# Second LayerNorm statistics on another tile of the four

**Profiler page.** How to read it: one execution, slowest core, us unless ns; L and a number is a source line. 1 busy time by engine, 2 the same in 40 slices (tenths; PEclk the granted TensorE clock), 3 DMA queues, 4 the chain that set the end, 5 groups by cost and what they waited for, 6 DMA issues and landing times.

```text
span 3466.9 us, 69292 instructions
## 1 busy us (share of the span) xinstructions
PE 3373.9 (97%) x27752; PEld 1516.5 (44%) x27752; DVE 3219.7 (93%) x3525; ACT 2652.9 (77%) x4946; POOL 811.9 (23%) x1045
## 2 busy tenths in 40 slices
PE   8989999999999999999999999999999999999998
PEld 4543333333333333333333333333333346677775
DVE  6778999999999999999999999999999949999997
ACT  5626888888888888888888888888888874444444
POOL 5830210101111001101010110011000016766665
PEclk9978999999999999999999999999999999999999
DMA  4531222222222122211122221122111112211110
GB/s 147 180 121 63 103 91 85 95 84 104 73 85 77 66 79 104 73 55 70 64 82 82 85 89 54 61 83 78 62 61 67 50 40 66 78 50 42 42 36 22
DMA packets 132973, 264.19 MB, mean 76 GB/s; under 512 B 30022, under 2 KB 84518, under 8 KB 114214
## 3 DMA queue, kind: packets, MB, share of 16 engines
q1 hardware_dynamic: 119520, 243.25, 19.9%
q10 hardware_dynamic: 13132, 16.52, 1.5%
HBM read 173.11 MB, written 84.93 MB: 74 GB/s over the span
## 4 chain that ended last, share of the span: by engine, by line
PE 83%; DVE 6%; ACT 4%; POOL 3%; issue 2%; DMA 1%; SPq 0%; ACTq 0%; POOLq 0%; DVEq 0%
PE ps L677 37%; PE ps L730 33%; PE ps L814 6%; PE ps L826 3%; ACT arena L941 2%; PE ps L740 1%; PE ps L717 1%; PE ps L648 1%; ACT arena L916 1%; POOL arena L1273 1%; PE ps L804 1%; DVE arena L1082 1%; POOL arena L1282 0%; DVE arena L1166 0%; DMA arena<-in_xT 0%
## 5 line engine op out<-in xcount | busy, mean ns | idle before, releaser
L1082 DVE TENSOR_REDUCE arena<-ps 128x1 f32<-128x1024 f32 x2048 | 2495.3, 1222 | 61.0 <-PE ps L677 44.9
L941 ACT ACTIVATE arena<-ps 128x512 f32<-128x512 f32 x4096 | 2222.0, 597 | 321.5 <-PE ps L717 236.5
L677 PE MATMUL ps<-kst,qst 48*128 48x512 f32 x4096 | 1518.9, 452 | 14.3 <-DVE arena L1082 12.3
L717 PE MATMUL ps<-qst,kst 51*128 51x512 f32 x4096 | 1497.8, 448 | 0.2
L730 PE MATMUL ps<-arena 128*32 128x256 f32 x16384 | 1309.9, 392 | 16.8 <-ACT arena L916 15.9
L677 PEld LDWEIGHTS ps<-kst,qst 48*128 48x128 f32 x4096 | 613.7, 188 | 871.9 <-DVE arena L1082 700.4
L730 PEld LDWEIGHTS ps<-arena 128*32 128x32 f32 x16384 | 326.3, 108 | 740.3 <-issue 409.0
L717 PEld LDWEIGHTS ps<-qst,kst 51*128 51x128 f32 x4096 | 608.4, 185 | 15.5 <-ACT arena L941 11.4
L1337 POOL TENSOR_TENSOR arena<-arena,ones 128x16 bf16<-128x16 f32 x64 | 14.2, 222 | 2305.1 <-DVE arena L1087 2305.1
L926 ACT ACTIVATE arena<-arena 128x256 f32<-128x256 f32 x64 | 32.7, 511 | 216.5 <-DVE arena L1179 216.5
L814 PE MATMUL ps<-wgT,arena 128*128 128x352 f32 x512 | 193.5, 460 | 0.3 <-DVE v_all L1232 0.3
(11 more groups left out here) (104 smaller groups left out, 2095.3 us busy)
## 6 DMA issues: line engine op xcount, KB each, us to landing
qk_parts<-arena SPq DMA_DIRECT2D x32, 1024.0 KB, 5.6
kst<-qk_parts SPq DMA_DIRECT2D x127, 256.0 KB
qst<-qk_parts SPq DMA_DIRECT2D x127, 256.0 KB
qk_whole<-arena SPq DMA_DIRECT2D x16, 1024.0 KB, 5.0
arena<-qk_whole SPq DMA_DIRECT2D x16, 1024.0 KB, 5.0
kst<-qk_parts SPq DMA_DIRECT2D x127, 128.0 KB
qst<-qk_parts SPq DMA_DIRECT2D x127, 128.0 KB
att<-arena SPq DMA_DIRECT2D x256, 34.0 KB
```

Of the source, the lines that this page charges most:

```text
L677: mm = nc.tensor.matmul(ps[:, i % S_BANKS, :], q[SROW:SROW + STACK, qt * P:(qt + 1) * P], k[SROW:SROW + STACK, kc * CHUNK:(kc + 1) * CHUNK ...
L717: nc.tensor.matmul(ps[:, bank_of_t(g.c, i), :], kst[g.u % 2][first:first + ROWS, kb * P:(kb + 1) * P], qst[g.u % 2][first:first + ROWS, qb ...
L941: nc.scalar.activation(pt[kb % 2][:, qb * CHUNK:(qb + 1) * CHUNK], ps[:, bank_of_t(g.c, i), :], ACT.Exp).then_inc(p_ready, 1)
L1082: nc.vector.tensor_reduce(mx[g.u % 2][:, i // 2, i % 2:i % 2 + 1], ps[:, bank:bank + 2, :].rearrange("p b t -> p (b t)"), AX.X, ALU.max).t ...
```

**Old kernel.**

| what | value |
|---|---|
| median of 3 runs | 3471.18 us (3470.55 to 3475.24) |
| profiled execution | 3468.84 us, span 3466.9 us |
| busy over the span | PE 97%, DVE 93%, ACT 77%, POOL 23% |
| 2900 to 3400 us, the last stage's even part | 52 tiles |
| 3000 to 3100 us | PE 94.54, DVE 93.27, ACT 42.15, POOL 71.24 us busy; granted clock 1.00 |

**Computes.**

```python
x = _layernorm(x + attention(x))         # q, k with rope, softmax, projection
gate = fp4_linear(x, w_gate)             # 256 -> 704
y = fp4_linear(x, w_up)
h = _silu(gate) * y
x = _layernorm(x + fp4_linear(h, w_down))   # 704 -> 256
# _layernorm: (x - mean) / sqrt(var + 1e-5) over the 256 columns
```

**Patch.** The second group's statistics are taken when tile 4k arrives, not 4k + 3: they cover tiles 4k - 3 to 4k, and tile 63 ends a last group of its own. `variance2` gets lag 11 in place of 10 and stands ahead of `quantise_xh` in VectorE's step; `inverse_root2` likewise on GpSimd, ahead of its rounding. `norm2` and `store_out` run one step later (lag 15), and the ring of second residuals has six buffers in place of five. GpSimd fills the second group's statistics with ones once, since the first group has only tile 0.

```diff
+LONG2 = 6
-def group_of(n):
-    return n if n.u == 3 else None
+def first_group(n):
+    return n.c // 4 if n.u == 3 else None
+def second_group(n):
+    if n.c == TILES - 1:
+        return TILES // 4
+    return n.c // 4 if n.u == 0 else None
+def second_group_with(n):
+    return (n.c + 3) // 4
...
-        y2_r = [take(C) for _ in range(LONG)]
+        y2_r = [take(C) for _ in range(LONG2)]
...
             def norm2(n):
-                act.wait_ge(ln2_step, n.quad(LN_STEPS, LN_STEPS))
+                act.wait_ge(ln2_step, LN_STEPS * second_group_with(n) + LN_STEPS)
...
-                (14, norm2), (14, store_out), (6, steady_x, 2), (8, steady_h), (7, lambda n: silu(n, 0)), (9, hT_out_of_psum),
+                (15, norm2), (15, store_out), (6, steady_x, 2), (8, steady_h), (7, lambda n: silu(n, 0)), (9, hT_out_of_psum),
...
             def residual2(n):
-                wait_after(dve, o_done, n.times(1, 1 - LONG))
+                wait_after(dve, o_done, n.times(1, 1 - LONG2))
...
-                (2, residual1, 6), (2, variance1, 4), (6, quantise_xh, 2), (8, quantise_last_h), (10, residual2),
-                (10, variance2), (7, silu_up), (8, late_sums)])
+                (2, residual1, 6), (2, variance1, 4), (11, variance2), (6, quantise_xh, 2), (8, quantise_last_h),
+                (10, residual2), (7, silu_up), (8, late_sums)])
...
+            nc.gpsimd.memset(bn[:, 4:8], 1.0)
...
-            run_straight(TILES, [(2, inverse_root1), (6, round_x), (8, round_h), (10, inverse_root2), (8, late_job)])
+            run_straight(TILES, [(2, inverse_root1), (11, inverse_root2), (6, round_x), (8, round_h), (8, late_job)])
```

More of the change, by code:

```diff
@@ L961, in norm2 @@
             def norm2(n):
-                act.wait_ge(ln2_step, n.quad(LN_STEPS, LN_STEPS))
+                act.wait_ge(ln2_step, LN_STEPS * second_group_with(n) + LN_STEPS)
                 wait_after(act, out_st[n.u], n.quad(16))
-                nc.scalar.activation(o_r[n.u], y2_r[n.c % LONG], ACT.Identity, bias=shift[:, 4 + n.u:5 + n.u],
+                nc.scalar.activation(o_r[n.u], y2_r[n.c % LONG2], ACT.Identity, bias=shift[:, 4 + n.u:5 + n.u],
                                      scale=rstd[:, 4 + n.u:5 + n.u]).then_inc(o_done, 1)
@@ L1096, in _, with variance @@
             invert_sums(At(0, G - 4))
-            def variance(n, cols, stats, stepped, refined):
-                e = group_of(n)
-                if not e:
+            def variance(n, group, cols, stats, stepped, refined):
+                if group is None:
                     return
-                at = lambda k: e.quad(VAR_STEPS, k)
+                at = lambda k: VAR_STEPS * group + k
                 g_bn, g_var, g_sums, g_d = bn[:, cols], var[:, cols], sums[:, cols], ln_d[:, cols]
-                dve.wait_ge(stats, e.times(1, 1))
-                wait_after(dve, refined, e.quad(LN_STEPS))
+                dve.wait_ge(stats, n.times(1, 1))
+                wait_after(dve, refined, LN_STEPS * group)
                 nc.vector.tensor_tensor(g_d, g_bn[:, :, 1], g_bn[:, :, 4], ALU.subtract).then_inc(stepped, 1)
@@ L1120, in variance1 @@
             def variance1(n):
-                variance(n, slice(0, 4), y_step, var1_step, ln1_step)
+                variance(n, first_group(n), slice(0, 4), y_step, var1_step, ln1_step)
             def variance2(n):
-                variance(n, slice(4, 8), y2_step, var2_step, ln2_step)
+                if n.c == 0:
+                    dve.wait_ge(b_const, 3)
+                variance(n, second_group(n), slice(4, 8), y2_step, var2_step, ln2_step)
             def residual1(n):
@@ L1134, in residual2 @@
                 dve.wait_ge(dn_psum, n.times(1, 1))
-                wait_after(dve, o_done, n.times(1, 1 - LONG))
-                nc.vector.tensor_tensor(y2_r[n.c % LONG], ps[:, 7, 0:C], x1_r[n.c % LONG], ALU.add).then_inc(y2_done, 1)
+                wait_after(dve, o_done, n.times(1, 1 - LONG2))
+                nc.vector.tensor_tensor(y2_r[n.c % LONG2], ps[:, 7, 0:C], x1_r[n.c % LONG], ALU.add).then_inc(y2_done, 1)
                 dve.wait_ge(y2_done, n.times(1, 1))
-                nc.vector.bn_stats(bn[:, 4 + n.u], y2_r[n.c % LONG]).then_inc(y2_step, 1)
+                nc.vector.bn_stats(bn[:, 4 + n.u], y2_r[n.c % LONG2]).then_inc(y2_step, 1)
             def blocks(a):
@@ L1379, in round_h, with inverse_root @@
                             n.times(2, hf + 1), hq_done, nb)
-            def inverse_root(n, cols, rooted, stepped, refined):
-                e = group_of(n)
-                if not e:
+            def inverse_root(n, group, cols, rooted, stepped, refined, normed, normed_before):
+                if group is None:
                     return
@@ L1389, in link @@
                     ins.then_inc(refined, 1)
-                    pool.wait_ge(refined, e.quad(LN_STEPS, k))
-                pool.wait_ge(stepped, e.quad(VAR_STEPS, VAR_STEPS))
+                    pool.wait_ge(refined, LN_STEPS * group + k)
+                pool.wait_ge(stepped, VAR_STEPS * group + VAR_STEPS)
                 nc.gpsimd.tensor_tensor(sd, var[:, cols], power[:, cols], ALU.pow).then_inc(rooted, 1)
-                pool.wait_ge(rooted, e.quad(1, 1))
+                pool.wait_ge(rooted, group + 1)
                 link(1, nc.gpsimd.tensor_tensor(u, sd, sd, ALU.mult))
@@ L1396, in inverse_root @@
                 link(3, nc.gpsimd.tensor_scalar(u, u, -0.5, 1.5, ALU.mult, ALU.add))
[L1397 to L1400, removed]
+                wait_after(pool, normed, normed_before)
                 link(4, nc.gpsimd.tensor_tensor(r, sd, u, ALU.mult))
@@ L1404, in inverse_root1 @@
             def inverse_root1(n):
-                inverse_root(n, slice(0, 4), root1_done, var1_step, ln1_step)
+                inverse_root(n, first_group(n), slice(0, 4), root1_done, var1_step, ln1_step, x1_done, n.c - 3)
             def inverse_root2(n):
-                inverse_root(n, slice(4, 8), root2_done, var2_step, ln2_step)
-            run_straight(TILES, [(2, inverse_root1), (6, round_x), (8, round_h), (10, inverse_root2), (8, late_job)])
+                inverse_root(n, second_group(n), slice(4, 8), root2_done, var2_step, ln2_step, o_done,
+                             n.c - 2 if n.c == TILES - 1 else n.c - 3)
+            run_straight(TILES, [(2, inverse_root1), (11, inverse_root2), (6, round_x), (8, round_h), (8, late_job)])
 def kernel(**inputs):
```

**Outcome.** The kernel needs nearly the same time, 0.23% less.

The changed kernel took 3459.93 us in the median of 12 runs (3456.94 to 3466.17), against 3469.92 us for the kernel before in its 12 (3463.79 to 3475.24): ratio 0.9977, 95% interval 0.9969 to 0.9985. By the ratio that is a gain of some 8 us, 5 to 11 by the interval; the medians differ by 10.0. The forecast was 3450 us, 21 under the 3471.18 measured until then. The profiled execution took 3458.09 us, span 3456.3 us.

What follows compares the result with a forecast made beforehand. TensorE and VectorE were taken to bound the last stage by turns. Some 20 us of TensorE's waits and about 1 us at the end were to come off the 3471.18 us measured until then: 3450 us, range 3443 to 3462.

Steps and rivals of the forecast that it cites:

- What bounds the stage: Last stage: TensorE sets the pace in plain steps of 9.07 us; around the 11.71 us step with both groups TensorE waits.
- The long step gets shorter: VectorE's step with both groups: taking out the second group's 2.25 us leaves some 9.46 us of 11.71.
- The size: Last stage: most of TensorE's waits expected as gain, some 20 us, with about 1 us more at the end.
- The ceiling: TensorE's waits for first residual and rounded x, 12.0 and 8.1 us over 500, about 25 us over the stage's 617.
- the waits for rounded x: TensorE waiting for GpSimd's rounded x around the step with both groups: 8.1 us over 500, counted in the gain's ceiling.
- VectorE's idle time of up to 0.9 us: Step two further on: idle time to take the group; at 2.25 us the step grows to about 10.4, near 1.2 almost fits.
- The end: End of the kernel: three tiles and not four stand behind the last group, about 1 us more gained.
- The way to a slower kernel: Early place delays quantisation, rounding and transpose by 2.25 us, 0.9 absorbed, long step gains nothing: 3492 us; chance of slower 0.03.

**Why the prediction was only half right.**

**What bounds the stage: right.** The prediction said that TensorE sets the pace of the plain steps, those of 9.07 us without statistics, and that VectorE holds it up around the long step with both groups. Before, TensorE waited 12.0 us there over 2900 to 3400 us for the first residual to free its bank; in the plain steps VectorE waits for TensorE by way of ScalarE's SiLU, 21.5 us before and 21.7 after. With VectorE's operations of both groups left out, TensorE waits 0.3 us over the same 500, and from tile 29 on all its steps are 9.07 us.

**The long step gets shorter: right.** From one first residual to the next VectorE took 11.71 us with both groups; some 9.46 was forecast once the second is out, and it is 9.44. TensorE's wait for the first residual, those 12.0 us, vanished. This is the main cause of the gain of 0.23% (ratio 0.9977): the two groups no longer fall into one step, and four tiles take 37.30 us and not 38.05, read near 3200 us of the span. Neither the other tile of the four nor the early place brought it: with the second group on the first one's tile, one step later, the ratio was 0.9973, and late in a step of its own 0.9969. With both groups early in one step there was no gain (1.0006), though there TensorE waited for rounded x, and some 1.2 us of that delay came from GpSimd, which had both groups' inverse roots to do ahead of x. A step of its own is not enough by itself: inside the quantisation the group delayed the rounding of h, and by way of GpSimd and ScalarE the next x, and the kernel took 3474.1 us (1.0013).

**The size: wrong.** The step that failed is the one from TensorE's waits to the gain. They were taken as its ceiling, 20.1 us over 500 or about 25 over the stage, and the gain as most of that, some 20; so the moved group was given a price of 5 us at most in its new place. The kernel gained some 8 us.

The ceiling itself was about right. From the projection of tile 9 to that of tile 63 the kernel before took 517.06 us and the kernel with both groups' VectorE operations left out 492.05, 25.0 less. But the change got only 5.65 of these (511.41 us). The second group costs 10.7 us at its new place (500.69 with its operations left out), and the first one 8.6. In whole times the kernel without the second group's operations took 0.9936 of the kernel before (0.9915 to 0.9957), 15 to 29 us less: what was forecast is about what the change would have gained if the moved group were free. Two things were wrong in the step.

First, it took the waits for rounded x, 8.1 us over 500, as a consequence of the long step. They are the price of a group that stands ahead of the quantisation. The change put a second group there, and these waits doubled to 17.0 us, 26 in place of 14. With the second group's VectorE operations left out they fell back to 8.3, and its step from 9.59 to 9.07 us; with both left out to 0.3. The forecast weighed the moved group against VectorE's idle time of up to 0.9 us; what it used up was the slack of x on its way over ScalarE and GpSimd to TensorE, 0.87 us in a plain step, against a group of 1.35.

Second, it read 2900 to 3400 us as one even stretch, and it is two. From tile 13 to 29 GpSimd also does eight products left over from attention, one in every second step. A group ahead of the quantisation meets one of them there, an operation of 0.17 us takes 1.20, and the step is 10.62 us. Before, one group of each four tiles stood there; now both do, and four tiles went from 39.07 to 39.38 us. Only the tiles outside that stretch gained, the four ahead of it 1.0 us and the 34 behind it 5.8. With the second group one step after the first it meets no product, and four tiles take 38.62 us there.

**The end: right in kind.** About 1 us was forecast for three last tiles in place of four. The stretch behind the last projection is 2.05 us shorter, of which one normalisation and its gap make 1.07 (0.60 and 0.47); the rest was not followed.

**The way to a slower kernel: right in kind, too large.** It said that the early place would delay rounded x by 2.25 us, of which 0.9 is absorbed, while the long step gains nothing. The delay is there, with 1.35 us and 0.87 absorbed, but the long step gained as well.

**Left open.** The step from tile 8 to 9 grew by 1.66 us with TensorE's clock (below), which no run ties to the change.

**What to carry to other kernels.**

When two jobs that come once in several tiles fall into one step of a pipeline, try them in different steps. Three such placings gained the same here, within their intervals, and a fourth, which held up the work of two other engines, gained nothing. Before counting a bottleneck's waits as gain, follow each wait to what causes it: a wait that the moved work itself causes moves along with it, and may come twice. Read the steps one by one, over each regime of the stage, and price a job at its new place by the slack of what stands behind it there, not by its engine's idle time alone. Leaving the job out bounds what any placing can bring.

**What the runs showed of the hardware.**

In these traces small VectorE operations on two tensors stretch until a GpSimd instruction that is already running is over. In the kernel after, the 128x4 operation shown above began at 2947.65, 0.10 us into GpSimd's product, and took 1.20 us, to 2948.85; the product ended at 2948.82. The same line takes 0.17 us at 3289.67, where GpSimd is idle. So a group of six small operations costs VectorE from 0.80 us (both groups early in one step, the second one) to 2.38 (2946.88 to 2949.26 in the kernel after), by its neighbours on GpSimd. The Trainium skill, page "SBUF — State Buffer", section "SBUF: two separate sides", says that VectorE operations with two SBUF inputs and GpSimd operations that read SBUF share a pair of ports as an exclusive lock for a whole instruction. This trace agrees, with the 1.20 us beside it.

In the step from tile 8 to 9 the kernels before and after both have TensorE wait 2.3 us for rounded x, and then run the same 12 matmuls. Timeline of TensorE, kernel before:

```profile
2862.64 0.44 PE L748 MATMUL ps<-ident,arena 128*128 128x128 f32 x2 [2.31 <-POOL arena L1365]
...
2862.91 2.76 PE L826 MATMUL ps<-wdT,arena 96*128 96x256 f32 x12
```

The same, kernel after:

```profile
2858.06 0.44 PE L762 MATMUL ps<-ident,arena 128*128 128x128 f32 x2 [2.30 <-POOL arena L1381]
...
2858.34 4.44 PE L840 MATMUL ps<-wdT,arena 96*128 96x256 f32 x12
```

After the same wait they took 2.76 us in one execution and 4.44 in the other. The granted clock was 1.00 from 2862.5 to 2865.5 us before and 0.63 from 2858.0 to 2862.6 after, which is most of the time at the lower of its two levels, 1.2 GHz in place of 2.4. A step of over 13.3 us there shows in four of the eight profiles; why in these four is open.
